# One gather or scatter at a time between GpSimd's multiplications, and another order in a group's first head

### What is the reference?

```python
def _L0_attn_ref(x, W_K, W_Q, W_V, W_O):       # 16 heads of 128
    k = jnp.einsum('ihd,bpd->biph', W_K, x)
    q = jnp.einsum('ihd,bpd->biph', W_Q, x)
    v = jnp.einsum('ihd,bpd->biph', W_V, x)
    scores = jnp.einsum('biph,biqh->biqp', k, q)
    masked = scores * mask - 1e10 * (1.0 - mask)           # causal
    attn = softmax(masked / sqrt(d_head), axis=-1)
    z = jnp.einsum('biqp,biph->biqh', attn, v)
    return jnp.einsum('df,bqf->bqd', W_O, z_flat)
...
# FFN: 8 experts, two of them for each row, hidden size 176
x = x + 0.5 * _L0_ffn_ref(_layernorm(x), gate_up_proj, down_proj, router_w)
x = x + _L0_attn_ref(_layernorm(x), W_K, W_Q, W_V, W_O)
x = x + 0.5 * _L0_ffn_ref(_layernorm(x), gate_up_proj, down_proj, router_w)
```

### Which lines change?

Four things change. On GpSimd each multiplication pair of one sequence is followed by at most one indirect DMA: the eight gathers of a group go at heads 3, 4, 6 and 7, two in each, and the scatters of heads 12 to 15 go one behind each sequence's pair. The wait for row_u (rows_step) and the wait for the routing now stand ahead of the first gather and the first scatter, between the two sequences. On VectorE the second half of the sums is at head 8 instead of 7. On TensorE, head 0 of a group computes the scores and the first half of the output projection of the old group's heads first and projects q after them, and it waits for xlo by halves of the columns, where it waited for all of it ahead of the head.

```diff
@@ -79,6 +79,9 @@
 SPARE_AT = VO_AT + VO_COLS + GT
 NEED_LEVELS = (((range(1, 3),), (range(1, 5, 3),)),
                ((range(4, 8, 3),), (range(4, 7, 2), range(7, 9))))
+
+
+GATHER_HEADS = (3, 4, 6, 7)
 
 
 def before_gap(nt):
@@ -580,8 +583,8 @@
             def project(done, ps, w, h, freed, H):
                 pe.wait_ge(freed, H)
                 for k in range(KT):
-                    if H == 0:
-                        pe.wait_ge(xlo_done, k + 1)
+                    if h == 0:
+                        pe.wait_ge(xlo_done, KT * (H // NH) + k + 1)
                     last = three(ps[:], wqk[0][:, h, w, k, :], wqk[1][:, h, w, k, :], xhi[:, k, :], xlo[:, k, :], k == 0, k == KT - 1)
                 last.then_inc(done, 1)
 
@@ -640,12 +643,14 @@
             def head(H, h, new=True, prev=True, prev2=True):
 
                 hp, hpp = (h - 1) % NH, (h - 2) % NH
-                if new:
+                if new and h > 0:
                     project(q_done, q_ps, 0, h, q_out, H)
                 if prev:
                     scores(H - 1, 1)
                 if prev2:
                     project_out(H - 2, hpp, 0)
+                if new and h == 0:
+                    project(q_done, q_ps, 0, h, q_out, H)
                 if new:
                     project(k_done, k_ps, 1, h, k_out, H)
                 if prev:
@@ -691,7 +696,6 @@
                     head(H, 0, new=False)
                     head(H + 1, 1, new=False, prev=False)
                 else:
-                    pe.wait_ge(xlo_done, KT * (a + 2))
                     head(H, 0)
                     head(H + 1, 1)
 
@@ -1308,7 +1312,7 @@
                             rows_out(0, a + 1)
                         if h == 5:
                             add_half(a + 1, 0)
-                        if h == 7:
+                        if h == 8:
                             add_half(a + 1, 1)
                     if route:
                         q, r = lr_pair(a - 1), RB + a - 1
@@ -1424,6 +1428,19 @@
                 pool.sem_inc(pool_passed, 1)
                 gather(g, (2 * k, 2 * k + 1), got_at, s_got)
 
+            def gather_one(g, t, c):
+
+                if t % 2 == 0 and c == 0:
+                    pool.wait_ge(add_step, 4 * (2 * g + t // 2))
+                    pool.sem_inc(pool_passed, 1)
+                at = g * TILES + t
+                p.indirect_dma_start(got_at[2 * (t % 2) + c], None, y_rows[0:MT * P, :],
+                                     bass.IndirectOffsetOnAxis(ap=row_u[:, c, at:at + 1], axis=0)).then_inc(s_got, 16)
+
+            def scatter_one(r, t, t0, c):
+                p.indirect_dma_start(x_slots, bass.IndirectOffsetOnAxis(ap=slot_u[:, c, t0 + t:t0 + t + 1], axis=0),
+                                     xn_at[t], None).then_inc(s_scatter[scatter_part(r)], 16)
+
             def normalise(H, b):
                 u = 2 * H + b
                 pool.wait_ge(rsum_done, u + 1)
@@ -1439,22 +1456,21 @@
 
             def attention_group(a, sums, route):
                 for h in range(2, NH):
-                    head(a * NH + h)
-                    if route:
-                        q, r = lr_pair(a - 1), RB + a - 1
-                        if h == 2:
-                            ln_rstd(q, lr_call(a - 1), TILES)
-                        if h == NH - TILES:
-                            routed(r, TILES)
-                        if h >= NH - TILES:
-                            scatter(r, (h - (NH - TILES),), (a - 1) * TILES, xn_at)
+                    H = a * NH + h
+                    for c in range(2):
+                        normalise(H - 1 + c, 1 - c)
+                        if sums and h in GATHER_HEADS:
+                            if h == GATHER_HEADS[0] and c == 0:
+                                pool.wait_ge(rows_step, 5 * (a + 2))
+                            gather_one(a + 1, GATHER_HEADS.index(h), c)
+                        if route and h >= NH - TILES:
+                            if h == NH - TILES and c == 0:
+                                routed(RB + a - 1, TILES)
+                            scatter_one(RB + a - 1, h - (NH - TILES), (a - 1) * TILES, c)
+                    if route and h == 2:
+                        ln_rstd(lr_pair(a - 1), lr_call(a - 1), TILES)
                     if sums:
                         q = la_pair(a + 1)
-                        if h == 3:
-                            pool.wait_ge(rows_step, 5 * (a + 2))
-                            gather_half(a + 1, 0)
-                        if h == 6:
-                            gather_half(a + 1, 1)
                         if h == 10:
                             ln_rstd(q, la_call(a + 1), TILES)
                 H = (a + 1) * NH
```

### What did one profiled run look like?

One profiled execution on the slowest core, in us unless ns is written; L12 is line 12 of the kernel. 1 busy time (PEld: TensorE's weight loads), 2 busy tenths in 40 slices (PEclk: granted clock), 3 DMA queues, 4 the chain that ended last, 5 costly groups with the idle time before them and its releaser, 6 DMA issues.

```text
span 1688.4 us, 32433 instructions
## 1 busy us (share of the span) xinstructions
PE 1553.6 (92%) x10304; PEld 1421.9 (84%) x10304; DVE 1034.9 (61%) x3520; ACT 774.8 (46%) x2213; POOL 555.8 (33%) x828
## 2 busy tenths in 40 slices
PE   5499999999999999999999999999999999889991
PEld 5489988888889888888988888888889898778991
DVE  6766765665655656555655655565555556668884
ACT  1345554554444444444444444444444455445551
POOL 2766102322333332332333233223323322301265
PEclk9999999999999999999999999999999999989996
DMA  6394441000000000000000000000000011125475
GB/s 243 110 306 129 144 141 70 14 1 1 13 14 20 7 26 1 26 13 13 14 14 19 8 20 18 16 4 23 14 14 14 28 46 30 59 85 162 149 241 162
DMA packets 71564, 102.65 MB, mean 61 GB/s; under 512 B 9324, under 2 KB 59116, under 8 KB 71404
## 3 DMA queue, kind: packets, MB, share of 16 engines
q1 hardware_dynamic: 39532, 48.14, 9.1%
q0 software_dynamic: 12288, 33.57, 6.2%
q10 hardware_dynamic: 19584, 18.88, 3.2%
HBM read 58.48 MB, written 42.07 MB: 60 GB/s over the span
## 4 chain that ended last, share of the span: by engine, by line
PE 72%; DVE 13%; POOL 5%; issue 4%; ACT 4%; DMA 1%; DVEq 0%; SPq 0%; POOLq 0%; ACTq 0%
PE bank L446 16%; PE bank L448 15%; PE bank L447 15%; PE bank L607 6%; PE bank L614 5%; PE bank L625 5%; PE bank L606 3%; PE bank L626 2%; POOL hi_plain L1419 2%; POOL area L1432 2%; ACT area L833 2%; PE bank L492 2%; PE bank L522 2%; PE bank L469 1%; PE bank L459 1%
## 5 line engine op out<-in xcount | busy, mean ns | idle before, releaser
L1432 POOL TENSOR_TENSOR area<-area,rsum 128x128 f32<-128x128 f32 (+1 forms) x512 | 248.4, 505 | 812.5 <-DVE rsum L1259 812.4
L723 ACT ACTIVATE area<-bank 128x512 f32<-128x512 f32 (+1 forms) x528 | 282.3, 538 | 405.5 <-PE bank L448 207.8
L833 ACT ACTIVATE area<-area,nmax 128x128 f32<-128x128 f32 (+1 forms) x512 | 228.3, 447 | 304.8 <-DVE nmax L1253 304.5
L446 PE MATMUL bank<-wall_hi,xhi 128*128 128x256 f32 (+2 forms) x1088 | 355.3, 327 | 6.0 <-DVE xlo L1139 5.5
L1265 DVE COPY area<-bank 128x384 f32<-128x384 f32 x256 | 142.5, 557 | 321.8 <-PE bank L614 321.5
L448 PE MATMUL bank<-wall_hi,xlo 128*128 128x256 f32 (+2 forms) x1088 | 319.8, 294 | 0.0
L447 PE MATMUL bank<-wall_lo,xhi 128*128 128x256 f32 (+2 forms) x1088 | 319.3, 293 | 0.0
L1253 DVE CUSTOM_DVE_ANT_0 area<-bank,causal 128x128 f32<-128x128 f32 (+1 forms) x512 | 163.1, 355 | 123.3 <-PE bank L607 120.0
L446 PE MATMUL bank<-xhi,wall_hi 128*128 128x512 f32 x512 | 212.9, 416 | 7.8 <-DVE xlo L1236 7.8
L446 PEld LDWEIGHTS bank<-wall_hi,xhi 128*128 128x128 f32 (+1 forms) x1088 | 206.8, 190 | 15.0 <-issue 13.1
L447 PEld LDWEIGHTS bank<-wall_lo,xhi 128*128 128x128 f32 (+1 forms) x1088 | 208.3, 191 | 0.2
(11 more groups left out here) (164 smaller groups left out, 2835.6 us busy)
## 6 DMA issues: line engine op xcount, KB each, us to landing
y_rows<-area ACTq DMA_DIRECT2D x72, 256.0 KB, 2.9
lo_plain<-ffn_w_dram SPq DMA_DIRECT2D x16, 608.0 KB, 6.8
area<-x_slots SPq DMA_DIRECT2D x72, 128.0 KB
lo_plain<-x_slots SPq DMA_DIRECT2D x72, 128.0 KB
resid<-x_dram SPq DMA_DIRECT2D x8, 512.0 KB, 7.0
lo_plain<-qk_w_dram SPq DMA_DIRECT2D x8, 512.0 KB, 6.3
out_dram<-resid SPq DMA_DIRECT2D x8, 512.0 KB, 3.3
lo_plain<-vo_w_dram SPq DMA_DIRECT2D x7, 512.0 KB, 7.0
```

What stands on the lines that cost most here:

```text
L446: mm(out_, a_hi, b_hi, start=start, stop=False, **kw)
L723: copy = lambda o, i: nc.scalar.activation(o, i, ACT.Copy)
L833: nc.scalar.activation(prob[b][:, cs], prob[b][:, cs], ACT.Exp, bias=nmax[:, b, i:i + 1], scale=-1.0, accum_out=psum_e[:, b, i:i + 1]).the ...
L1432: p.tensor_tensor(prob[b][:, cs], prob[b][:, cs], rsum[:, b, i:i + 1].to_broadcast([P, w]), ALU.mult).then_inc(norm_done, 1)
```

### What were the times without the change?

| | |
|---|---|
| time, median of 3 runs | 1694.25 us (1692.7 to 1697.7) |
| the profiled execution | 1690.45 us, its span 1688.4 us |
| granted TensorE clock, mean | 0.985 |
| TensorE busy | 1553.6 us (92% of the span) |
| VectorE busy | 1034.9 us (61%) |
| ScalarE busy | 774.8 us (46%) |
| GpSimd busy | 555.8 us (33%) |
| chain that ended last | PE 72%, DVE 13%, POOL 5%, issue 4%, ACT 4%, DMA 1% |

### Did it help?

New time over old: 0.9897, so faster.

| | before | after |
|---|---|---|
| time, median of 4 runs | 1695.45 us (1692.7 to 1697.7) | 1677.13 us (1675.1 to 1678.62) |
| ratio to before | 1 | 0.9897 (95% interval 0.988 to 0.9914) |
| the profiled execution, its span | 1690.45 us, 1688.4 us | 1677.32 us, 1674.4 us |
| granted TensorE clock, mean | 0.985 | 0.984 |
| GpSimd busy | 555.8 us | 558.5 us |

The kernel is 18.3 us faster by the medians.

A forecast was written before the change was run, and what follows sets the result against it. The prediction took TensorE as attention's bound, with only short recurring waits to win. Its sum was 1694.25 - 8.4 (gathers) - 6 (sums) + 5.3 (head 0) = 1685.2 us; forecast 1685, between 1679 and 1692.

The forecast's parts named there:

- Gathers at head 3: Behind head 3: single gathers cut TensorE's 2.62 us wait to 1.4, saving 1.2 in 7 groups, 8.4 us.
- Sums at head 8: Behind head 7: VectorE's second sums move away, about 1.0 us saved in 6 groups, 6 us.
- New order of head 0: Head 0: the output projection goes first but needs zlo; k's projection starts 0.75 us later in 7 groups, 5.3 lost.
- Waiting for xlo by halves: Head 0, TensorE: brings nothing, as zlo is later than both halves.
- The forecast's way to a slower kernel: Head 3's late multiplication delays VectorE's chain, all 2.6 us returns, head 0 costs twice; about 1699 us; slower 0.08.
- Scatters: Scatters on GpSimd at heads 12 to 15: had slack already, so they bring nothing.

### Why was the prediction wrong?

Forecast was 1685 us, between 1679 and 1692; the time is 1677.1 us. The kernel became faster mainly because GpSimd no longer issues four gathers in a row ahead of a multiplication that TensorE waits for: with the gathers in fours again and all else as changed, it took 1695.5 us, 18.4 more, of which 10.4 are waits and the rest goes with a lower clock. The second cause is that VectorE's sums no longer fall into the head of its top-k (choosing each row's experts), 8.1 us; the new order of head 0 took 4.1 us back. These mechanisms and their signs were foreseen. Two steps failed. The terms of the sum were mis-sized, the one of the sums most (6 us forecast, 8.1 measured). And the wait of 2.6 us was priced by its idle time alone, while the clock that falls behind it, 1.4 to 1.6 us each time, was put at nothing.

**Gathers at head 3, forecast 1.2 us saved in each of 7 groups, 8.4 us.** The mechanism was right, with the first gather ahead of head 3's multiplication, waiting for row_u, and a rest of the wait: forecast 1.4 us, measured 1.26. The saving was 1.33 to 1.35 us, 9.4 in all. The second four gathers, at head 6, had also cost 1.0 us in group 0, which the forecast left out. Moving the first gathers one place back, behind that multiplication, took the rest of the wait away and 8.2 us from the median (1668.9 us). One rule here: GpSimd's instructions run in order, so a wait for a list of rows also holds back a ready multiplication. The Trainium skill's page "TensorE: Matmul & The Clock Gate", in "Architectural detail: the array is 16× 32×32, not 1× 128×128", says that each of GpSimd's cores takes its work strictly first in, first out. The trace of the engine as a whole agrees: GpSimd idled 5.85 us for row_u with the multiplication behind it.

**Sums at head 8, forecast 1.0 us in 6 groups, 6 us.** This term was mis-sized. The forecast took the longest idle time of the wait, 1.05 us, but the six groups' idle times are 0.70 to 1.05 us and the time from head to head shortened by 1.37 to 1.73 us, in each group 0.68 more than its idle time. In the group with 1.05 us, start to start, the multiplication behind the wait began 1.20 us late (an idle time is counted from the modelled end of the one before, and they overlap), the pair it belongs to took 0.11 longer, the next transpose came 0.36 late with a wait of its own (0.20 idle), and the scores behind it 0.06 later still: 1.73 us. It gave 9.2 us in these groups, less 1.1 at head 8 of group 0, where VectorE also splits weights: 8.1 us. With this move alone the kernel before showed the same 8.1 us by heads, though its time fell by 3.8 us only (1691.0 against 1694.7), as its mean clock was also lower, 0.977 to 0.980 against 0.980 to 0.984.

**New order of head 0, forecast 0.75 us lost in 7 groups, 5.3 us.** The mechanism was right (the output projection waits for zlo, which VectorE writes after the split of x): the wait rose from 0.76 to 1.36 us, and the loss was 0.58 us in each, 4.1 us. It is smaller than forecast because q's projection took 1.39 us where it no longer follows the wait, and the output projection 0.82; the forecast had 1.5 and left the other as it was (0.89). With the old order and the wait for all of xlo put back, the kernel took 1671.9 us. Waiting for xlo by halves brought nothing, as forecast: behind zlo TensorE never waited for xlo. The forecast's way to a slower kernel did not come: of the 2.6 us at head 3 1.26 stayed, and head 0 cost less than the figure, not twice as much.

**Scatters, forecast nothing.** Before and after, heads 12 to 14 differ by under 0.02 us in groups 0 to 6, and head 15 by the new order's 0.58 us alone. No run took the scatters alone.

The terms sum to 9.4 + 1.0 + 8.1 - 4.1 = 14.4 us, against the 9.1 forecast; less 0.3 us by which attention began later, that is the 14.0 us of the spans to 0.1. From the 1694.25 us at which the forecast started, terms of the measured sizes give 1679.9 us, just inside its range. What takes the time out of the range is the rest, the clock.

**What the forecast left out: the clock.** Behind a wait of 2.6 us TensorE's granted clock fell from 2.4 to 1.2 GHz in some groups. One fall cost 1.4 to 1.6 us. The profiled execution of before had one in its seven waits, so it looked like an exception. The changed kernel with the gathers in fours had six, 9.1 us beside 10.4 us of waiting; the kernel before with only the sums moved also had six. In the changed kernel, and in the two made from it that keep the single gathers, none of these places had a fall. The profiled execution of before was the quickest of the set: its span was 1688.4 us at a mean clock of 0.985, while 16 others of the same kernel spanned 1689.6 to 1695.1 us (median 1691.95), from 0.984 down to 0.980, and all those at 0.980 and 0.981 spanned 1694.0 us or more. The four executions of after spanned 1673.0 to 1676.5 us at 0.984 to 0.985. These 3.5 us of span (1691.95 less 1688.4) are the size of two or three falls. With the 14.0 us of the profiles they make 17.5 us, and the last 0.7 us of the 18.3 is that the kernel before measured 1695.45 us (median of 4) in one set and 1694.72 (of 16) in the other. The falls of executions without a trace were not seen, so for these 3.5 us the cause is inferred from their clock: its median was 0.983 against 0.985 in the profile, and 0.002 of 1690 us is 3.4 us (an estimate). Where those falls lay is open; one profile, of the kernel before with the sums moved, has low clock in the first stage too.

On this the Trainium skill, in "TensorE: Matmul & The Clock Gate", part "What's actually happening", says that the gate was measured at two rates only, and that the number of multiplications that run at the low one at a kernel's start varies from run to run. The rows agree with the first: multiplications of 256 columns followed each other at 0.21 us or at 0.12 us. Of a kernel's start no run here was looked at, but in attention the same wait was followed by a fall in one group of seven in one kernel and in six in another. What stays open is why the share differs so between kernels whose wait is equally long, and whether keeping TensorE at work in the wait would prevent it; that was not tried, so that the wait brings the fall is argued from where the falls lie.

### What carries over to other kernels?

Where a DMA issue shares an engine with a small operation on the critical chain, place it singly behind that operation, at the first place at which its addresses are ready; an issue placed ahead holds up the chain by its own wait. Size a wait from landmark to landmark on the engine that bounds, as the idle time of one row misses the overlap before it and the waits and the slower start behind it. One profiled execution is not enough to price a wait of 2 to 3 us on TensorE: compare its span and clock with those of the timed ones, since the wait can cost more than half as much again in clock (1.4 to 1.6 us beside 2.6).

### What did the runs show of the hardware?

- A wait of 2.6 us on TensorE, in work that is otherwise dense, was at times followed by a fall of the granted clock to 1.2 GHz: in 13 of the 21 such waits that the profiles of three kernels hold (1, 6 and 6 of seven). A wait of 2.4 us near the end of attention had a fall beside it in four of the six kernels' profiles. At the changed kernel's seven waits of 1.22 to 1.26 us and seven of 1.36 us there was none. A fall behind the 2.6 us wait cost 1.4 to 1.6 us.
- An indirect gather of 128 rows holds GpSimd for 0.95 to 1.1 us, with 0.3 us between two of them. Four in a row hold it for 5 us. Between multiplications with 3.1 to 4.2 us of idle time between them, single ones at heads 4, 6 and 7 cost TensorE nothing: heads 4 and 7 took as long as without them, to 0.04 us, and head 6 as long as with four in a row, or 1.0 us less.
